# The start of a gated cross-attention kernel: another order of loads, projections and stacking transfers

### What does this kernel compute?

```python
# x (4, 512, 256), ctx (4, 1601, 256), 16 heads of 16; all float32
q, k, v = layernorm(x) @ wq + bq, ctx @ wk + bk, ctx @ wv + bv      # split into heads
attn    = softmax(q @ k.T / sqrt(16)) @ v
x       = x + tanh(g_xattn) * (attn @ wo + bo)
gates   = entmax_1.5(layernorm(x) @ Wr + br)                         # 8 experts, F = 1024
y       = sum_e gates[e] * (relu(layernorm(x) @ W1[e] + b1[e]) @ W2[e] + b2[e])
out     = x + tanh(g_ffn) * y
```

### What was edited?

SyncE's first loads become: context chunk 0, wk, x, wv, the bias columns, the identity, wq, chunk 1 and the rest (before: x, identity, chunk 0, wk, wq, columns, chunk 1, wv). On TensorE the keys of chunk 0 come first, then the passes of the first two v tiles, four matmuls at a time, around the transposes of x, then v tile 2, the two halves of q as jobs of their own, v tile 3, the next key chunk and v job 2, and only then the first two units; key chunk 2 of the first half now comes behind them. Banks are given to jobs by a table instead of a ring. The transfers of q's high part are issued once q's first half is written out, ahead of the one that carries its low part. Splits change engines: wq's low part and chunk 2's low part go from VectorE to GpSimd, wv's low part from GpSimd to VectorE, chunk 3's high part from VectorE to ScalarE. Warm-up matmuls go from 78 and 12 to 60 and twice 4.

```diff
--- before.py
+++ after.py
@@ -170,12 +170,17 @@
 
 
 
-        JOBS = [("x",), ("k", 0, 0), ("k", 1, 0), ("q",), ("k", 0, 1), ("v", 0), ("v", 1), ("k", 0, 2), ("k", 0, 3),
-                ("k", 1, 1), ("k", 1, 2), ("k", 1, 3), ("v", 2), ("v", 3), ("v", 4), ("v", 6), ("v", 5)]
+        JOB_BANK = {("k", 0, 0): 4, ("k", 1, 0): 5, ("x",): 2, ("v", 0): 6, ("q", 0): 7, ("q", 1): 1, ("v", 1): 3,
+                    ("k", 0, 1): 4, ("v", 2): 5, ("k", 0, 2): 6, ("k", 0, 3): 7, ("k", 1, 1): 4, ("k", 1, 2): 5,
+                    ("k", 1, 3): 6, ("v", 3): 7, ("v", 4): 4, ("v", 6): 7, ("v", 5): 7}
+        JOBS = list(JOB_BANK)
         NJ = len(JOBS)
         LATE_V = {0: ("v", 6), 1: ("v", 5)}
-        RING = 4
         job_at = {job: i for i, job in enumerate(JOBS)}
+
+        def same_bank_before(job):
+            users = [other for other in JOBS[:job_at[job]] if JOB_BANK[other] == JOB_BANK[job]]
+            return users[-1] if users else None
 
         LOWS = [job for job in JOBS if job[0] != "v"]
         low_at = {job: i for i, job in enumerate(LOWS)}
@@ -191,9 +196,8 @@
                               kp[KPARTS[j]][hp:128:GP, m, CHUNK[first]:CHUNK[end]].bitcast(fp32))\
                    .then_inc(S_(done), 16)
 
-        def stack_q(eng, m):
-            eng.wait_ge(S_("rows_set"), 1)
-            for j in range(NB):
+        def stack_q(eng, m, part):
+            for j in [j for j in range(NB) if QPARTS[j] == part]:
                 eng.dma_start(q_st[j:128:SLOTS, GP * m:GP * m + GP, :].bitcast(fp32),
                               qp[QPARTS[j]][:, m, :].bitcast(fp32))\
                    .then_inc(S_(f"q_in{m}"), 16)
@@ -205,9 +209,7 @@
             eng.wait_ge(S_(f"q_in{m}"), 16 * NB)
 
         def ring_bank(job):
-            if job in LATE_V.values():
-                return pv_acc
-            return bank[4 + job_at[job] % RING]
+            return bank[JOB_BANK[job]]
 
 
 
@@ -317,7 +319,7 @@
         NH = E * FT
         LAG = 3
 
-        WARM_START, WARM_KEYS, WARM_COPY, WARM_TURN, WARM_NORM, WARM_SPLIT = 78, 12, 2, 4, 26, 4
+        WARM_START, WARM_KEYS, WARM_COPY, WARM_TURN, WARM_NORM, WARM_SPLIT = 60, 4, 2, 4, 26, 4
         ROUTE_AT = 5
         GATE_STEPS = 22
         ROOT_STEP = 11
@@ -380,14 +382,14 @@
                     eng.dma_start(w2_raw[e % 2][:, :, :].rearrange("p f d -> p (f d)"), W2[e, :, :])\
                        .then_inc(S_(f"w2_in{e % 2}"), 16)
 
-                eng.dma_start(x_sb[:, :, :].rearrange("p i d -> p (i d)"), x).then_inc(S_("x_in"), 16)
-                eng.dma_start(ident[:, :], ident_in).then_inc(S_("ident_in"), 16)
                 load_chunk(0)
                 load_w("k", wk)
+                eng.dma_start(x_sb[:, :, :].rearrange("p i d -> p (i d)"), x).then_inc(S_("x_in"), 16)
+                load_w("v", wv)
+                eng.dma_start(cols_c[:, :], cols).then_inc(S_("cols_in"), 16)
+                eng.dma_start(ident[:, :], ident_in).then_inc(S_("ident_in"), 16)
                 load_w("q", wq)
-                eng.dma_start(cols_c[:, :], cols).then_inc(S_("cols_in"), 16)
                 load_chunk(1)
-                load_w("v", wv)
                 load_chunk(2)
                 load_chunk(3)
                 eng.dma_start(rows_b[:, :], rows.broadcast_to([128, NROWS])).then_inc(S_("late_in"), 16)
@@ -412,14 +414,18 @@
                 eng.wait_ge(S_("rows_set"), 2)
                 first_k_hi(0)
                 first_k_lo(0)
-                wait_low(eng, ("q",))
-                stack_q(eng, 0)
+                eng.wait_ge(S_("proj_read"), job_at["q", 0] + 1)
+                stack_q(eng, 0, 0)
+                wait_low(eng, ("q", 0))
+                stack_q(eng, 0, 1)
                 for c in range(1, NCH):
                     first_k_hi(c)
                     first_k_lo(c)
                 for g in range(1, GP):
                     stack_k(eng, g, 0, NCH, f"k_in{g}")
-                stack_q(eng, 1)
+                wait_low(eng, ("q", 1))
+                for part in range(2):
+                    stack_q(eng, 1, part)
                 wait_low(eng, ("k", 1, NCH - 1))
                 for g in range(GP, NG):
                     stack_k(eng, g, 0, NCH, f"k_in{g}")
@@ -469,7 +475,8 @@
                                       ALU.subtract).then_inc(S_(f"w{n}_split"), 1)
 
                 inverse_deviation(0)
-                weight_lo("v")
+                weight_lo("q")
+                ctx_lo(eng, 2)
                 ctx_lo(eng, 3)
                 set_rows(1)
                 eng.wait_ge(S_("ident_in"), 16)
@@ -516,6 +523,8 @@
 
                 def ctx_hi(c):
                     eng.wait_ge(S_(f"ctx_in{c}"), 16)
+                    if c == NCH - 1:
+                        eng.wait_ge(S_("pad_made"), 1)
                     eng.activation(cT_hi[:, :, chunk(c)], raw_chunk(c), ACT.Copy).then_inc(S_(f"c_hi{c}"), 1)
 
                 def evacuate(job):
@@ -539,24 +548,28 @@
                             _, m, c = job
                             places = [(0, width(c), kp[0][:, m, chunk(c)], BK + m)]
                         else:
-                            places = [(S * m, S, qp[0][:, m, :], BQ + m) for m in range(KT)]
+                            m = job[1]
+                            places = [(0, S, qp[0][:, m, :], BQ + m)]
                         for o, w, dst, b in places:
                             last = eng.activation(dst, src[:, o:o + w], ACT.Identity, bias=cols_c[:, b:b + 1])
                         last.then_inc(S_("proj_read"), 1)
 
                 ctx_hi(0)
                 weight_hi("k")
-                evacuate(("x",))
-                weight_hi("q")
+                weight_hi("v")
                 eng.wait_ge(S_("cols_in"), 16)
                 evacuate(("k", 0, 0))
-                weight_hi("v")
+                weight_hi("q")
                 evacuate(("k", 1, 0))
-                evacuate(("q",))
+                evacuate(("x",))
+                evacuate(("v", 0))
                 ctx_hi(2)
+                evacuate(("q", 0))
+                evacuate(("q", 1))
+                evacuate(("v", 1))
                 evacuate(("k", 0, 1))
-                evacuate(("v", 0))
-                evacuate(("v", 1))
+                ctx_hi(3)
+                evacuate(("v", 2))
                 evacuate(("k", 0, 2))
                 evacuate(("k", 0, 3))
                 for c in range(1, NCH):
@@ -565,7 +578,7 @@
                 eng.wait_ge(S_("late_in"), 48)
                 eng.activation(tg[:, :], rows_b[:, GX:GX + 2], ACT.Tanh).then_inc(S_("tanh_made"), 1)
                 eng.activation(wr_hi[:, :, :], wr_raw[:, :, :], ACT.Copy).then_inc(S_("wr_hi"), 1)
-                for n in range(2, 5):
+                for n in range(3, 5):
                     evacuate(("v", n))
 
                 def expert_hi(e, q):
@@ -667,7 +680,8 @@
                             _, m, c = job
                             places = [(0, width(c), kp[1][:, m, chunk(c)], kp[0][:, m, chunk(c)], BK + m)]
                         else:
-                            places = [(S * m, S, qp[1][:, m, :], qp[0][:, m, :], BQ + m) for m in range(KT)]
+                            m = job[1]
+                            places = [(0, S, qp[1][:, m, :], qp[0][:, m, :], BQ + m)]
                         for o, w, dst, hi, b in places:
                             last = eng.scalar_tensor_tensor(dst, src[:, o:o + w], cols_c[:, b:b + 1],
                                                             hi.bitcast(fp32), ALU.add, ALU.subtract)
@@ -675,31 +689,26 @@
 
                 eng.memset(warm_bf[:, :], 0.0).then_inc(S_("warm_set"), 1)
 
-                def ctx_hi(c):
-                    eng.wait_ge(S_(f"ctx_in{c}"), 16)
-                    if c == NCH - 1:
-                        eng.wait_ge(S_("pad_made"), 1)
-                    eng.tensor_copy(cT_hi[:, :, chunk(c)], raw_chunk(c)).then_inc(S_(f"c_hi{c}"), 1)
-
+                def weight_lo(n):
+                    eng.wait_ge(S_(f"w{n}_hi"), 1)
+                    eng.tensor_tensor(w_lo[n][:, :, :], w_raw[n][:, :, :], w_hi[n][:, :, :].bitcast(fp32),
+                                      ALU.subtract).then_inc(S_(f"w{n}_split"), 1)
+
+                ctx_lo(eng, 0)
+                weight_lo("k")
                 eng.wait_ge(S_("x_in"), 16)
                 row_stats(0)
+                weight_lo("v")
                 normalise(0)
-                ctx_lo(eng, 0)
-                eng.wait_ge(S_("wk_hi"), 1)
-                eng.tensor_tensor(w_lo["k"][:, :, :], w_raw["k"][:, :, :], w_hi["k"][:, :, :].bitcast(fp32),
-                                  ALU.subtract).then_inc(S_("wk_split"), 1)
+                low_part(("k", 0, 0))
+                eng.wait_ge(S_("ctx_in1"), 16)
+                eng.tensor_copy(cT_hi[:, :, chunk(1)], raw_chunk(1)).then_inc(S_("c_hi1"), 1)
+                low_part(("k", 1, 0))
                 low_part(("x",))
-                eng.wait_ge(S_("wq_hi"), 1)
```

(86 more changed lines are left out.)

### Where does the old version spend its time?

One profiled execution on the slowest core, in us unless ns is written; L12 is line 12 of the kernel. 1 busy time (PEld: TensorE's weight loads), 2 busy tenths in 40 slices (PEclk: granted clock), 3 DMA queues, 4 the chain that ended last, 5 costly groups with the idle time before them and its releaser, 6 DMA issues.

```text
span 210.8 us, 4871 instructions; the slowest of 8 cores (210.4 to 210.8 us)
## 1 busy us (share of the span) xinstructions
PE 204.4 (97%) x1882; PEld 163.1 (77%) x1882; DVE 165.6 (79%) x329; ACT 149.2 (71%) x311; POOL 37.7 (18%) x57
## 2 busy tenths in 40 slices
PE   8999998999999999999999999999999999999993
PEld 8998876445554545544479999998999999999993
DVE  2596898889999899976854889887898788978552
ACT  2464425888889999898803978985888888888440
POOL 8127970000002350517001003100000000000000
PEclk9999999999999999999999999999999999999999
DMA  6973375739920006004100066655156655000001
GB/s 139 268 231 122 120 296 225 297 129 260 317 98 3 0 3 199 5 0 131 72 0 3 0 205 201 199 199 196 44 188 202 199 190 188 0 3 0 0 3 50
DMA packets 7079, 26.27 MB, mean 125 GB/s; under 512 B 1384, under 2 KB 3312, under 8 KB 5008
## 3 DMA queue, kind: packets, MB, share of 16 engines
q1 hardware_dynamic: 7056, 25.96, 37.8%
HBM read 19.98 MB, written 0.26 MB: 96 GB/s over the span
## 4 chain that ended last, share of the span: by engine, by line
PE 90%; ACT 5%; DVE 3%; issue 1%; DVEq 0%
PE psum L1274 22%; PE psum L1294 21%; PE psum L1197 13%; PE psum L1011 9%; PE psum L1073 7%; PE psum L1184 7%; PE psum L1004 5%; ACT prob L593 3%; DVE mx L721 1%; PE psum L1088 1%; ACT o_sb L583 1%; PE psum L1141 1%; PE psum L1103 1%; DVE divided L784 1%; PE psum L1324 1%
## 5 line engine op out<-in xcount | busy, mean ns | idle before, releaser
L721 DVE TENSOR_REDUCE mx<-psum 128x2 f32<-128x800 f32 (+2 forms) x64 | 61.5, 990 | 7.2 <-PE psum L1073 6.7
L593 ACT ACTIVATE prob<-psum 128x512 f32<-128x512 f32 (+1 forms) x112 | 57.3, 570 | 10.1 <-PE psum L1184 7.7
L838 DVE TENSOR_TENSOR w_lo<-w_raw,w_hi 128x512 fp32r<-128x512 f32 x56 | 38.5, 688 | 11.8 <-ACT w_hi L577 11.7
L577 ACT ACTIVATE w_hi<-w_raw 128x512 fp32r<-128x512 f32 x64 | 40.4, 631 | 0.0
L1294 PE MATMUL psum<-w_hi,h_hi 128*128 128x256 f32 x128 | 36.1, 282 | 0.0
L1294 PE MATMUL psum<-w_hi,h_lo 128*128 128x256 f32 x128 | 35.9, 281 | 0.0
L1294 PE MATMUL psum<-w_lo,h_hi 128*128 128x256 f32 x128 | 35.8, 280 | 0.0
L1197 PE MATMUL psum<-prob,v_sb 128*17 128x256 f32 (+1 forms) x416 | 35.1, 385 | 0.5
L1274 PE MATMUL psum<-xT_hi,w_hi 128*128 128x256 f32 x128 | 33.2, 281 | 0.0
L628 ACT ACTIVATE r_sb<-psum,cols_c 128x256 f32<-128x256 f32 x64 | 30.3, 473 | 4.2 <-PE psum L1274 3.0
L1274 PE MATMUL psum<-xT_hi,w_lo 128*128 128x256 f32 x128 | 32.9, 280 | 0.0
(11 more groups left out here) (166 smaller groups left out, 272.7 us busy)
## 6 DMA issues: line engine op xcount, KB each, us to landing
w_raw<-in_W SPq DMA_DIRECT2D x16, 1024.0 KB, 5.3
k_st<-kp_hi SPq DMA_DIRECT2D x14, 200.2 KB, 2.3
k_st<-kp_lo SPq DMA_DIRECT2D x7, 200.2 KB, 2.3
ctx_raw<-in_ctxT SPq DMA_DIRECT2D x2, 400.0 KB, 7.9
q_st<-qp_hi SPq DMA_DIRECT2D x4, 128.0 KB, 2.2
ctx_raw<-in_ctxT SPq DMA_DIRECT2D x1, 402.0 KB, 6.1
ctx_raw<-in_ctxT SPq DMA_DIRECT2D x1, 399.0 KB, 9.3
k_st<-kp_hi SPq DMA_DIRECT2D x6, 50.0 KB, 1.9
```

The lines of the kernel that those rows point to most:

```text
L577: eng.activation(dst, raw, ACT.Copy).then_inc(S_("we_hi"), 1)
L593: eng.activation(prob[gs % PR][0:r, 0:len(tiles), h, :], score_bank(gs, h)[0:r, 0:S * len(tiles)] .rearrange("p (n s) -> p n s", s=S), ACT ...
L721: eng.tensor_reduce(mx2[:, g % 2, st, :, c], slot_of(item).rearrange("p (h t) -> p h t", h=HG)[:, :, 0:real_width(c)], AX.X, ALU.max).then ...
L838: eng.tensor_tensor(dst, raw, hi.bitcast(fp32), ALU.subtract).then_inc(S_("we_lo"), 1)
```

### How fast was the old version?

| | |
|---|---|
| median of 3 runs | 212.99 us |
| time of the profiled execution | 212.56 us |
| its span (slowest core) | 210.8 us |
| spans of the 8 cores | 210.4 to 210.8 us |
| granted TensorE clock | 0.998 to 1.0 |
| PE busy | 204.4 us (97%) |
| PEld busy | 163.1 us (77%) |
| DVE busy | 165.6 us (79%) |
| ACT busy | 149.2 us (71%) |
| POOL busy | 37.7 us (18%) |
| DMA | 26.27 MB in 7079 packets, mean 125 GB/s |

### What was expected?

It took the kernel to be bound by when TensorE gets real work, then by TensorE itself. From 212.99 us it took 0.8 for earlier q_st and 0.2 for v tiles, giving 212.0 us, range 210.8 to 213.3.

### What happened to the run time?

The kernel now needs 2.5% more time.

The changed kernel takes 218.3 us (median of 4 runs, 217.4 to 218.81) against 212.99 us: slower by 5.3 us, ratio 1.0246, 95% interval 1.0204 to 1.0288.

A forecast was written before the change was run, and what follows sets the result against it.

The forecast's parts named there:

- Keys start near 6.7 us, context chunk 0 lands near 5 us, x's statistics start near 7.5 us: Kernel's start: loading chunk 0 first brings key work 2.6 us earlier, while x's statistics start 3.3 us later.
- The last q transfer at about 15.5 us, q_st (the stacked rows of q) complete near 17.7 us: Before the first score unit: last q transfer at 15.5 against 16.28 us, q_st complete 0.8 us earlier, against 18.49 us.
- The sum: Whole kernel: 212.99 us before, less 0.8 for earlier q_st and 0.2 for v tiles done early, gives 212.0 us.
- TensorE waits on and off before the first unit, which the sum puts at nothing: Before the first score unit: the projections fit in front of q_st's completion, with TensorE waiting on and off.
- The v tiles done earlier leave less for later: 0.2 us gained: After the first unit: 6 wide matmuls replace 12 half-width ones, 0.3 us at most, entered in the sum as 0.2.
- All that follows is a dense stream, so a shift reaches the end nearly whole: After 33.70 us: the work is dense, so a shift of the first unit reaches the end nearly whole.
- The strongest way to the other side, 213.7 us: Before the first unit: x lands later, q's chain slips 1.5 us and TensorE sits idle, giving 213.7 us.

### Why was the prediction wrong?

The prediction was 212.0 us, a gain of 1 us with a range of 210.8 to 213.3; measured were 218.3 us, 5.3 us slower than before. The main cause is one line of the new order on TensorE: v job 4, 12 matmuls of the value projection, stood in the wait for VectorE's maxima, where it cost nothing, and now stands ahead of the last score unit, where TensorE is the limit. That is paid twice, as time on TensorE's path and as a granted clock that falls from 1.0 (2.4 GHz) to 0.5 (1.2 GHz) for some us behind the wait that is now empty. Put back alone it brought 218.3 down to 215.8 us; moved alone in the kernel before it took that from 213.43 to 216.65 us. The second cause is q, and with it the first unit, 1.4 us later on the mean of the cores. The third is 0.9 us in the stretch from the first unit to the attention's first scores, whose cause is argued and not shown.

Step by step:

- *Keys start near 6.7 us, context chunk 0 lands near 5 us, x's statistics start near 7.5 us.* Right: the keys started between 6.5 and 7.6 us on the eight cores, chunk 0 was split from 4.0 to 5.6 us, the statistics began at 7.1 to 8.1 us.
- *The last q transfer at about 15.5 us, q_st (the stacked rows of q) complete near 17.7 us.* Wrong, and this is the first step that failed. The transfer left at 17.0 us on the mean (16.3 to 18.0), and the first unit started at 19.7 us instead of 18.3, not at 17.7. The sum followed x's loading and two splits, but not the order on VectorE between them and x's low part: the copy of context chunk 1 stands in between, and of the loads that the start needs chunk 1 is the last: the copy began at 11.3 to 12.7 us. With x's low part put ahead of that copy the first unit came at 18.90 us on the mean and the time was 217.28 us. The sum also took 4 and 12 warm-up matmuls as gone; twice 4 stand there instead of 12. VectorE and GpSimd also got in each other's way: on two of the cores GpSimd's low part of chunk 2 had started first, and VectorE's of chunk 1 then took 2.3 to 2.5 us instead of 1.0; on five others VectorE was first with 1.0 us, and GpSimd's took 2.2 to 2.5 us instead of 1.75. That didn't hold up the transfer of q's low part, which left right behind the two of the high part on all eight cores; it made TensorE wait 0.5 and 0.7 us for chunk 1 on the two cores.
- *TensorE waits on and off before the first unit, which the sum puts at nothing.* Right in the profiled execution of the changed kernel: the granted clock was 1.00 on all eight cores from 10 to 32 us. It doesn't hold in general. In an execution with fillers (warm-up matmuls) in the later wait one core had its clock fall to 0.52 behind these holes, began its first unit at 23.08 us and was the slowest; and with the new start ahead of the order of before, where a wait of 0.5 to 1.7 us for key chunk 3 comes on top, the kernel took 217.3 us against 213.08, and the clock fell on five of the eight cores (spans 213.4 to 216.9 us, the three others 212.2 to 212.4 us).
- *The v tiles done earlier leave less for later: 0.2 us gained.* Wrong in sign, and the costliest step. The work between the first unit and the attention is indeed shorter, but what counted is where it stands. The stretch grew from 15.07 to 16.71 us: 0.7 us for v job 4 (it stayed at 16.00 us with that put back). For the other 0.9 us, key chunk 2 behind the first units instead of ahead of them is the likely cause, as it leaves VectorE idle there and late at the end; no run moved it alone. With the whole order of before the stretch was 16.1 us on cores at full clock, of which 1.0 us is the wait for key chunk 3, and 15.58 us with that wait filled.
- *All that follows is a dense stream, so a shift reaches the end nearly whole.* The shift did, but the stream behind the scores was 1.33 us longer on the mean. That is clock, a term that the sum doesn't have: with 26 warm-up matmuls in the wait for the maxima it was 176.84 us (before 177.17) instead of 178.50, and with v job 4 back in that wait 177.02 us.
- *The strongest way to the other side, 213.7 us.* It named the late x and TensorE's idling, and had the sign right, but priced the delay of q alone: neither the clock nor the moved v job was in it, and the range stood on it.

The Trainium skill, "TensorE: Matmul & The Clock Gate", section "What's actually happening", says that the gate passes either half or all of the pulses, by how busy TensorE has been. The traces agree: matmuls of 256 columns came every 0.12 us or every 0.21 us, and the granted clock in short windows came down to 0.50 and never below. The Trainium skill, "SBUF — State Buffer", section "Who interferes with whom", says that an operation of VectorE with two inputs in SBUF contends with a GpSimd instruction that reads SBUF, and calls the port pair that they share an exclusive lock. The trace agrees: the low part of chunk 1 took 2.27 us on VectorE where GpSimd's had started 0.33 us before, and 0.99 us in the kernel before.

What holds of the causes together: with x's low part first, the units and projections in the order of before, and the holes ahead of the first unit and behind the second filled with warm-up matmuls, the kernel with the new loads took 214.0 us beside 213.19, ratio 1.0032 [1.0008, 1.0056]. So the new load order and the v passes around x, freed of their side effects, are worth nothing here: the keys start 2 us earlier, and the first unit, which waits for q, does not.

### What carries over to other kernels?

Before a job is moved out of a wait, ask what the wait costs when it is empty: its own length on the job's new place, and the clock behind it. An early start of one operand is worth nothing where the first unit needs both; follow the later one through every engine's queue, and look there for an operation whose data is loaded last. On a kernel whose TensorE is 97% busy at full clock, price a new hole as a range: its own length where the clock holds, and 1.3 to 1.7 us on top where it falls, as it did behind the emptied wait here.

### What was not expected of the hardware?

- The clock fell for short holes, and not for all. On one core of the changed kernel TensorE was busy 1.37 of 3 us in the wait for the maxima and the clock was at 0.62 in the next 3 us; with warm-up matmuls in that wait it was busy 2.68 of 3 us, and the clock stayed at 1.00. In the same execution it had stayed at 1.00 behind 2 us of which TensorE was busy 0.35. Which cores were hit varied from run to run: in the changed kernel's four timed runs the clock of a core was 0.976 to 1.000, and cores at 1.000 had spans of 212.5 to 213.6 us.
- The last transfer of q took 2.1 us from issue to landing on seven cores of the changed kernel, but 4.2 us on core 2 (17.40 to 21.56 us). In its window an instruction load of 16 KB held one of the 16 DMA engines for about 2 us from 17.93 us on (the first line, of 17 to 19.2 us: 5.7% of 16 engines), and the rest of q's bytes came at 16 to 32 GB/s (the second line, of 19.2 to 21.8 us):

```profile
q8 instruction: 1, 0.02, 5.7%
```

```profile
GB/s 0 0 0 0 0 0 0 0 0 0 0 32 0 16 0 16 16 0 16 0 16 16 0 32 16 32 163 352 247 74 0 0 0 0 0 0 197 320 222 50
```

  The other traces bear this out. The changed kernel and its seven variants with the new start give 64 cases, one for each core. In 14 of them the instruction load was under way at or after the issue of q's last transfer, and the transfer took 2.4 to 4.9 us; in the 50 where the load had ended before the issue it took 2.1 us, but for one of 2.5. It would also explain why putting x's low part first, with the order of before, brought the first unit forward by 0.15 us only: the transfer left 1.0 us earlier and so met the load on five of the eight cores. No run moved the load by itself, so this is a regularity and not an experiment. The Trainium skill, "Runtime: NRT & Kernel Launch", section "Instruction fetch mechanics", says that instructions are refilled in blocks of 16 KiB by DMA; the trace agrees, with one packet of 0.02 MB there.
